# A pair-attention kernel: block transposes on VectorE, scaling on ScalarE, products of four steps at a time

### What does this kernel compute?

```python
ROW, COL = np.triu_indices(40, k=1)
p = x[:, ROW, :]                      # x: 2048 x 40 x 64, f32
q = x[:, COL, :]
inner = p * q                         # 780 pairs of fields
h = jax.nn.relu(jnp.einsum('bpe,he->bph', inner, W1) + b1)
logits = jnp.einsum('bph,oh->bpo', h, W2) + b2
attn = jax.nn.softmax(logits, axis=1)
pooled = jnp.sum(inner * attn, axis=1)
return pooled @ Wl.T + bl
```

### Which lines change?

TensorE's transposes of the chunks and ScalarE's copies of them out of PSUM are gone. The loads put 32-number pieces of the rows side by side, and VectorE transposes blocks of 32 by 32 straight into `xt`. The scaling by Wl moves from VectorE, after step 8n-3, to ScalarE, after step 8n-9; it waits for `xt_ready`, which VectorE raises when `extend` is done, after its step 8n-2. The products of four steps (half of a chunk) come from one instruction for each half of the fields, in place of two steps. W1 is turned by VectorE too, and the first chunk's loads are cut into a small first part and the rest.

```diff
@@ sizes
-    WARM_UP = [12, 12]
+    BLOCK = 32
+    BLOCKS = CHUNK_DUOS * FIELDS // BLOCK
+    GROUP = 4
+    FIRST_BLOCKS = FIRST_DUOS * FIELDS // BLOCK
+    WARM_UP = 24
-        x_rows = [sb(f"x_rows{s}", [P, TT, 2, EMBED]) for s in range(2)]
+        x_rows = [sb(f"x_rows{s}", [P, CHUNK_DUOS * FIELDS]) for s in range(2)]
@@ places in the order of the steps
-        TURN_AT = -13
+        TURN_AT = -6
+        SPREAD_AT = -2
+        SCALE_AT = -9
         GRAM_AT = -5
-        SPREAD_AT = -3
+        turn_after = {n * CHUNK_STEPS + TURN_AT: n for n in range(1, CHUNKS)}
+        spread_after = {n * CHUNK_STEPS + SPREAD_AT: n for n in range(1, CHUNKS)}
+        scale_after = {max(n * CHUNK_STEPS + SCALE_AT, 1 + n): n for n in range(1, CHUNKS)}
@@ loads, blocks of 32 rows by 32 numbers side by side
+        def rows_of(n, half, part, first, last):
+            at = half * EMBED + part * BLOCK
+            to = x_rows[n % 2][at:at + BLOCK, first * BLOCK:last * BLOCK].rearrange("r (c e) -> r c e", e=BLOCK)
+            of = x_chunks[half, n, first * BLOCK:last * BLOCK, part * BLOCK:(part + 1) * BLOCK]
+            return to, of.rearrange("(c r) e -> r c e", r=BLOCK)
...
             for n in range(CHUNKS):
                 if n + 2 < CHUNKS:
-                    sp.wait_ge(slots_filled, count_to("turn", n))
-                    load_chunk(n + 2)
+                    sp.wait_ge(x_turned, n + 2)
+                    load_rows(n + 2)
@@ TensorE
-            def turn_chunk(n):
-                pe.wait_ge(x_loaded[n % 2], 32 * (n // 2 + 1))
-                wait_for_slot("turn", n)
-                for t in range(TT):
-                    last = nc.tensor.transpose(banks_of("turn", n)[:, t * P:(t + 1) * P],
-                                               x_rows[n % 2][:, t, :, :].rearrange("p h e -> p (h e)"), ident[:, :])
-                last.then_inc(slots_filled, 1)
...
-                                w1_block[rows, of:of + QUAD], inner[rows, at:at + HALF], start=True, stop=True,
+                                w1_turned[rows, part * QUAD:(part + 1) * QUAD], inner[rows, at:at + HALF], start=True, stop=True,
@@ ScalarE
-            def copy_turned(n):
-                act.wait_ge(slots_filled, count_to("turn", n))
...
+            def scale_rows(n):
+                act.wait_ge(xt_ready, n + 2)
+                if n == 0:
+                    act.wait_ge(wl_loaded, 2 * 16)
+                else:
+                    act.wait_ge(slots_filled, count_to("gram", n - 1))
+                whole = xt[n % XT_RING][:, :].rearrange("p (d f) -> p d f", f=EXT)
+                nc.scalar.activation(x_scaled[:, :].rearrange("p (d f) -> p d f", f=FIELDS), whole[:, :, 0:FIELDS],
+                                     ACT.Copy, scale=wl_col[:, 0:1]).then_inc(scaled_ready, 1)
...
             for s in range(STEPS):
                 relu(s, 0)
                 relu(s, 1)
-                if s in turn_after:
-                    copy_turned(turn_after[s])
+                if s == 0:
+                    scale_rows(0)
+                if s in scale_after:
+                    scale_rows(scale_after[s])
                 if s in gram_after:
                     copy_gram(gram_after[s])
@@ VectorE
+            def turn(n, first, last):
...
+                nc.vector.transpose(whole[:, duos, 0:FIELDS],
+                                    x_rows[n % 2][:, first * BLOCK:last * BLOCK].rearrange(
+                                        "p (d f) -> p d f", f=FIELDS)).then_inc(x_turned, 1)
...
-            def scale_rows(n):
...
                 if s >= INNER_RING:
-                    dve.wait_ge(slots_filled, count_to("layer", s + 1 - INNER_RING, 1))
+                    dve.wait_ge(slots_filled, count_to("layer", s + GROUP - 1 - INNER_RING, 1))
...
                 for half in range(2):
-                    shifts_to_19(to, at, 2 * STEP_DUOS, xt[n % XT_RING], half)
+                    shifts_to_19(to, at, duos, xt[n % XT_RING], half)
                     if half == 0:
-                        shift_20(to, at, xt[n % XT_RING])
+                        shift_20(to, at, duos, xt[n % XT_RING])
...
             for s in range(STEPS):
                 if s < 2:
                     first_products(s)
-                elif s % 2 == 0:
-                    products(s)
+                elif s == 2:
+                    products(s, 2 * STEP_DUOS)
+                elif s % GROUP == 0:
+                    products(s, GROUP * STEP_DUOS)
...
-                if s in spread_after:
-                    extend(spread_after[s])
-                    scale_rows(spread_after[s])
+                if s in turn_after:
+                    turn(turn_after[s], 0, BLOCKS)
+                if s in spread_after:
+                    extend(spread_after[s], 0, CHUNK_DUOS)
```

More of the change, by code:

```diff
@@ L46, in pair_attention_kernel @@
     CHUNKS_PER_ROUND = ROUND_STEPS // CHUNK_STEPS
-    TT = CHUNK_DUOS * FIELDS // P
-    U = FIELDS // TT
+    BLOCK = 32
+    BLOCKS = CHUNK_DUOS * FIELDS // BLOCK
+    GROUP = 4
     RING = 4
@@ L62, in pair_attention_kernel @@
     GRAM_END = GRAM_PAIRS * FIELDS
-    assert P * TT == CHUNK_DUOS * FIELDS and U * TT == FIELDS and SPAN % TT == 0
-    assert GRAM_END <= BANK and FIELDS <= TILE and TT * P <= 2 * BANK and ROUND_STEPS == QUAD
+    assert BLOCK * BLOCKS == CHUNK_DUOS * FIELDS and BLOCK * FIRST_BLOCKS == FIRST_DUOS * FIELDS
+    assert GRAM_END <= BANK and FIELDS <= TILE and EMBED == 2 * BLOCK and ROUND_STEPS == QUAD
     with ExitStack() as ctx:
@@ L76, in pair_attention_kernel @@
         ident = sb("ident", [P, P])
-        w1_rows = sb("w1_rows", [P, P])
-        w1_block = sb("w1_block", [P, P])
+        w1_rows = sb("w1_rows", [P, HIDDEN])
+        w1_turned = sb("w1_turned", [P, HIDDEN])
         w2_window = sb("w2_window", [P, 2 * QUAD - 1])
@@ L118, in pair_attention_kernel @@
         ident_ready = sem("ident_ready")
-        first_turned = sem("first_turned")
+        x_turned = sem("x_turned")
+        w1_ready = sem("w1_ready")
         w1_loaded = sem("w1_loaded")
+        first_loaded = sem("first_loaded")
         wl_loaded = sem("wl_loaded")
@@ L151, in inner_to @@
         def inner_to(s, half):
-            return 2 + half + (2 * s if s < 2 else 3 * (s // 2) + 2)
-        TURN_AT = -13
+            return 2 + half + (2 * s if s < 2 else 5 if s < GROUP else 3 * (s // GROUP) + 5)
+        TURN_AT = -6
+        SPREAD_AT = -2
+        SCALE_AT = -9
         GRAM_AT = -5
-        SPREAD_AT = -3
         gram_after = {max(n * CHUNK_STEPS + GRAM_AT, 1 + n): n for n in range(CHUNKS)}
-        turn_after = {max(n * CHUNK_STEPS + TURN_AT, 1): n for n in range(1, CHUNKS)}
-        spread_after = {max(n * CHUNK_STEPS + SPREAD_AT, 1 + n): n for n in range(1, CHUNKS)}
-        place = {("turn", 0): 0, ("weights", 0): 1}
+        turn_after = {n * CHUNK_STEPS + TURN_AT: n for n in range(1, CHUNKS)}
+        spread_after = {n * CHUNK_STEPS + SPREAD_AT: n for n in range(1, CHUNKS)}
+        scale_after = {max(n * CHUNK_STEPS + SCALE_AT, 1 + n): n for n in range(1, CHUNKS)}
+        place = {}
         for s in range(STEPS):
@@ L169, in pair_attention_kernel @@
             place["layer", s, 1] = len(place)
-            if s in turn_after:
-                place["turn", turn_after[s]] = len(place)
             if s in gram_after:
@@ L186, in pair_attention_kernel @@
         SUMS_AT = [13, 14]
-        x_chunks = x.rearrange("(h c b) f e -> h c (b f e)", h=2, b=CHUNK_DUOS).rearrange(
-            "h c (p t e) -> h c p t e", p=P, t=TT)
+        x_chunks = x.rearrange("(h c b) f e -> h c (b f) e", h=2, b=CHUNK_DUOS)
         y_dram = y.rearrange("(a r k) o -> r a (k o)", a=2, k=ROUND_DUOS)
+        def rows_of(n, half, part, first, last):
[3 more added lines that the diff above has]
+            return to, of.rearrange("(c r) e -> r c e", r=BLOCK)
         block = ctx.enter_context(nc.Block())
@@ L195, in _, with load_rows @@
         def _(sp):
-            def load_chunk(n):
+            def load_rows(n):
                 for half in range(2):
-                    sp.dma_start(x_rows[n % 2][:, :, half, :], x_chunks[half, n]).then_inc(x_loaded[n % 2], 16)
+                    for part in range(2):
+                        to, of = rows_of(n, half, part, 0, BLOCKS)
+                        sp.dma_start(to, of).then_inc(x_loaded[n % 2], 16)
             def store_gram(n):
@@ L224, in _ @@
             halves = [slice(half * HIDDEN, (half + 1) * HIDDEN) for half in range(2)]
-            sp.dma_start(x_rows[0][:, :, 0, :], x_chunks[0, 0]).then_inc(x_loaded[0], 16)
-            sp.wait_ge(zeroed, 1)
+            for half in range(2):
+                for part in range(2):
+                    to, of = rows_of(0, half, part, 0, FIRST_BLOCKS)
+                    sp.dma_start(to, of).then_inc(first_loaded, 16)
             for rows in halves:
-                sp.dma_start(w1_rows[rows, rows], w1).then_inc(w1_loaded, 16)
```

(73 more changed lines are left out.)

### What did one profiled run look like?

One profiled execution on the slowest core, in us unless ns is written; L12 is line 12 of the kernel. 1 busy time (PEld: TensorE's weight loads), 2 busy tenths in 40 slices (PEclk: granted clock), 3 DMA queues, 4 the chain that ended last, 5 costly groups with the idle time before them and its releaser, 6 DMA issues.

```text
span 1130.7 us, 63330 instructions
## 1 busy us (share of the span) xinstructions
PE 1119.2 (99%) x29021; PEld 558.1 (49%) x29021; DVE 1008.4 (89%) x1169; ACT 982.5 (87%) x1220; POOL 0.7 (0%) x6
## 2 busy tenths in 40 slices
PE   9999999999999999999999999999999999999996
PEld 5544444446444444444454444444544444445453
DVE  8999979799797998979899797997979979799792
ACT  6888888888988989888888888889888888898885
POOL 0000000000000000000000000000000000000000
PEclk9999999999999999999999999999999999999998
DMA  3131221222212221222212213131131221212110
GB/s 76 25 68 30 63 41 27 66 41 55 39 30 63 42 57 35 48 47 40 64 29 52 47 34 70 25 68 35 29 70 30 63 41 26 68 35 58 29 18 31
DMA packets 220375, 51.32 MB, mean 45 GB/s; under 512 B 216016, under 2 KB 216016, under 8 KB 220112
## 3 DMA queue, kind: packets, MB, share of 16 engines
q1 hardware_dynamic: 219456, 47.11, 20.3%
q10 hardware_dynamic: 656, 0.16, 0.1%
HBM read 34.11 MB, written 13.12 MB: 42 GB/s over the span
## 4 chain that ended last, share of the span: by engine, by line
PE 98%; DVE 1%; ACT 0%; issue 0%; POOLq 0%; POOL 0%; DVEq 0%; ACTq 0%
PE slot L300 60%; PE logit_bank L320 30%; PE slot L282 4%; PE slot L269 4%; DVE inner L464 1%; PE logit_bank L329 0%; ACT hidden L391 0%; DVE weighted L529 0%; DVE row_max L515 0%; PE slot L356 0%; DVE x_scaled L452 0%; DVE stats L518 0%; DVE weighted L537 0%; DVE part L592 0%; PE slot L361 0%
## 5 line engine op out<-in xcount | busy, mean ns | idle before, releaser
L391 ACT ACTIVATE hidden<-slot,b_col 128x780 f32<-128x780 f32 x1024 | 876.0, 910 | 117.4 <-PE slot L300 116.7
L464 DVE TENSOR_TENSOR inner<-xt 128x1520 f32<-128x1520 f32 (+1 forms) x514 | 875.5, 1730 | 1.1
L300 PE MATMUL slot<-inner,w_block 64*32 64x390 f32 x16384 | 785.5, 488 | 0.3
L300 PEld LDWEIGHTS slot<-inner,w_block 64*32 64x32 f32 x16384 | 315.7, 107 | 331.6 <-issue 288.6
L320 PE MATMUL logit_bank<-hidden,w_window 64*32 64x390 f32 x8192 | 447.0, 487 | 0.6 <-ACT hidden L391 0.6
L320 PEld LDWEIGHTS logit_bank<-hidden,w_window 64*32 64x32 f32 x8192 | 159.0, 105 | 177.4 <-issue 83.7
L496 DVE COPY logits<-logit_bank 128x780 f32<-128x780 f32 x15 | 14.6, 971 | 83.8 <-PE logit_bank L320 83.8
L457 DVE TENSOR_TENSOR inner<-xt 128x80 f32<-128x80 f32 x256 | 60.1, 235 | 0.0
L374 ACT COPY xt<-slot 128x640 f32<-128x640 f32 (+1 forms) x65 | 44.5, 686 | 14.1 <-PE slot L269 14.1
L269 PEld LDWEIGHTS slot<-ident,x_rows 128*128 128x128 f32 x320 | 34.2, 141 | 40.2 <-issue 40.0
L282 PE MATMUL slot<-xt,x_scaled 64*40 64x40 f32 x4096 | 52.9, 205 | 0.0
(11 more groups left out here) (38 smaller groups left out, 35.3 us busy)
## 6 DMA issues: line engine op xcount, KB each, us to landing
x_rows<-in_r_x SPq DMA_DIRECT2D x127, 160.0 KB, 3.1
gram<-gram_dram SPq DMA_DIRECT2D x32, 400.0 KB, 3.8
gram_dram<-gram_rows SPq DMA_DIRECT2D x512, 12.5 KB
gram_dram<-gram_rows SPq DMA_DIRECT2D x256, 25.0 KB
x_rows<-in_r_x ACTq DMA_DIRECT2D x1, 160.0 KB, 3.4
w_rows<-in_L_rec_W SPq DMA_DIRECT2D x2, 16.0 KB, 2.5
wl_col<-in_L_rec_Wl SPq DMA_DIRECT2D x2, 0.2 KB, 2.3
b_col<-in_L_rec_b SPq DMA_DIRECT2D x2, 0.2 KB, 2.3
```

Of the source, the lines that this page charges most:

```text
L300: last = nc.tensor.matmul(banks[to:to + QUAD, ab * BANK:ab * BANK + HALF], w1_block[rows, of:of + QUAD], inner[rows, at:at + HALF], start= ...
L391: nc.scalar.activation(hidden[s % RING][:, half * PAIRS:(half + 1) * PAIRS].rearrange("p (a n) -> p a n", a=2), banks_of("layer", s, half) ...
L464: nc.vector.tensor_tensor(window_view(inner, to + half * HALF, [[PAIRS, duos], [SPAN, SHIFTS], [1, SPAN]]), window_view(fields, at + half ...
```

### How fast was the old version?

| | |
|---|---|
| median of 3 runs | 1132.5 us (1132.02 to 1132.98) |
| span of the profiled execution | 1130.7 us |
| time of the profiled execution | not listed apart; the three runs took 1132.98, 1132.50 and 1132.02 us |
| PE busy | 1119.2 us (99%) |
| DVE busy | 1008.4 us (89%) |
| ACT busy | 982.5 us (87%) |
| PE in the chain that ended last | 98% |

### Did it help?

Change in run time: +2.6%.

The changed kernel took 1161.39 us (median of 4 runs, 1161.22 to 1164.61), the kernel before 1132.6 us. The ratio is 1.026, with a 95% interval of 1.0245 to 1.0274: 2.6% slower. The profiled execution took 1161.38 us, with a span of 1159.6 us (before: 1130.7 us).

What follows compares the result with a forecast made beforehand. The prediction took TensorE to bound the kernel: 1132.5 us, less 45 for removed transposes, plus 39 for stalls after rounds, plus 8 at the start, gives 1134.5. It said 1136 us, range 1116 to 1156.

Steps and rivals of the forecast that it cites:

- TensorE bounds: Whole kernel: nearly the whole chain is TensorE's own work; its chunk transposes, 0.7 us for each of 64 chunks, are removed.
- 45 us in the sum: TensorE's removed chunk transposes: the saving subtracted for 61 turns; early turns saved at the start are counted in that term.
- A new wait after each round: After each round ScalarE waits 3 us for VectorE's extend before scaling, and TensorE stalls some 2.6 us.
- The path on VectorE: After a round, from 498.07 to 516.3: softmax, four-step products, transpose, four-step products, sums, then extend.
- 15 times 2.6 us, 39 us: TensorE's stall of 2.6 us after each of 15 rounds, added to the time as 39 us.
- The slack of the slots: After a round, TensorE can go on for about 1 us on its slots when ScalarE's relus come late.
- 8 us at the start: At the start the wait for the extend is paid twice, and step 9 comes about 8 us later than before.
- A slower TensorE after its stalls: After the stalls: this, or a longer transpose, would take the time to 1155 us; not in the sum.
- small waits: Waits between engines, priced at nothing in the sum, lean upward; the forecast was therefore raised from 1134.5 to 1136 us.

### Why was the prediction right about the wait and wrong about the time?

**The main cause.** The changed kernel took 1161.4 us in place of 1132.6 because ScalarE now waits for VectorE once a round. The scaling went to ScalarE seven steps ahead of the place where VectorE makes its input ready, with a small copy, the extend. After each round VectorE has no such lead, since it waits for the logits before it goes on. ScalarE waits 2.86 us with the relus behind it, TensorE runs out of PSUM slots and stalls 2.67 us, and in 11 of 15 rounds its clock then halves for 3.4 us. With the extend alone moved ahead by four steps, the kernel took 1093.9 us; with the scaling alone back on VectorE, 1096.5 us. So the change without this wait is 3.2 to 3.5% faster than the kernel before, and the wait with all that follows is worth 65 to 68 us.

**TensorE bounds, and loses 0.7 us of transposes for each chunk: right; 45 us in the sum: slightly high.** A chunk with no wait in it lasts 16.66 us after and 17.35 us before, 0.69 us less. Over 64 chunks that is 44 us. But the sum subtracts 45 us for 61 of them, the other three being in its term for the start; 61 at 0.69 us are 42.1 us.

**A new wait after each round: right in place and size.** It was forecast as 3 us on ScalarE and 2.6 us on TensorE; the trace has 2.86 and 2.67 us. The path on VectorE was forecast at 18.2 us from the copy of the logits to the end of the extend (498.07 to 516.3; its terms add up to 516.1), and took 18.1 us (512.57 to 530.65). The scaling was put at 0.6 us, which is VectorE's time for it; on ScalarE it takes 0.74 us from its start to the next relu's. The transpose was estimated at 0.75 us and takes 0.76 us from its start to that of the next instruction. The Vector Engine (DVE) Microarchitecture Reference of the Trainium skill says (section 3.8) that the block transpose is pipelined to one element per cycle per lane. By that rule it runs at the products' rate, and the trace agrees: 0.76 us for 640 elements, 3.24 us for 3040, which is 1.03 ns for each further element and about 0.1 us fixed.

**15 times 2.6 us, 39 us: somewhat low.** A round without a fall of the clock lasts 69.58 us, and one with no wait at all, with the extend moved, 66.67 us. The wait costs 2.91 us a round, 44 us in all. That is more than the 2.67 us of idle time, which the trace counts from the end of the last matmul: the sixteen matmuls before the stall start at 528.92 us and the next ones at 532.46, 3.54 us later, where without a stall it is 0.65 us. The difference is 2.89 us. The slack of the slots, forecast as about 1 us, was thus 0.7 us: 2.86 us of wait and 0.74 us of scaling, less 2.89 us.

**8 us at the start: right.** TensorE's last score matmuls ahead of the Gram matrices of chunk 2, in step 11, started at 42.44 us in place of 33.95, 8.5 us later. Three transposes fewer between there and the first copy of the logits leave about 6.4 us, and the copy was 6.0 us later than before. With the extend moved it was still 2.4 us later: the start has other costs, which no run took apart.

**The step that failed: the granted clock after a stall was priced at nothing.** A slower TensorE after its stalls stood in the prediction only as what would take the time to 1155 us, and not in the sum. It measured 1.7 us in each of 11 rounds, 18.7 us. The run that tells it from the wait filled the stall with eight dummy matmuls: the wait on ScalarE stayed at 2.85 us, the clock stayed full after every round, and the kernel took 1143.4 us. That is 18.0 us less, and the rounds last 69.6 us. The forecast was a sum of 1134.5 us, rounded up to 1136 for small waits. That sum, plus these 18.7 us, plus 4.7 us for the wait and 2.9 us for the transposes, gives 1160.8 us. Without the falls the time would have lain inside the range, at 1143 us. But the falls alone would have brought the forecast of 1136 us only to 1155, the time that it named for a slower TensorE; the other two terms, low by 7.6 us together, took it past the end of the range at 1156.

The page TensorE: Matmul & The Clock Gate of the Trainium skill describes in its section on HAM oscillation bursts of matmuls parted by waits, with a lowered clock at the start of each burst, and puts the loss at half of the time spent at the low clock. The trace agrees on the loss: 3.4 us at half clock, 1.7 us longer rounds. In 4 of 15 rounds a stall of about the same length brought no fall.

**Rivals.** The loss could have come from the smaller loads (304,564 packets in place of 220,375), from the transposes on VectorE or from the products in lumps of four steps. That is refuted: all three are in the two kernels of 1093.9 and 1096.5 us, which are faster than the kernel before.

### What carries over to other kernels?

When an operation moves to another engine, work out where in its own program the producer stands at that moment, not only how busy it is: here VectorE idled 8.6 us before each softmax and was still 2.9 us late some fifteen microseconds on, because a wait in the middle of its program takes its lead away. Put what another engine waits for as early as its inputs allow; moving one copy of 0.3 us ahead of one group of products was worth 67.5 us. And price a stall of TensorE by what the clock does after it as well: cutting the stall from 2.67 to 1.44 us, with the extend one step earlier, gave back 34 us, about twice what the stall alone accounts for (15 rounds of 1.1 us).

### What did the runs show of the hardware?

- Of 15 stalls of 2.54 to 2.90 us, with TensorE's work before and after dense, 11 were followed by a half clock for 3.4 us and four by nothing, the longest among these four. A stall of 5.02 us at the start was followed by a granted clock of 0.50 as well. A stall of 1.44 us was followed by a full clock in 15 rounds. What decides among nearly equal stalls was not tested.
- Eight matmuls that compute nothing of use, put into each such stall (2.05 us of work), kept the clock at 1.00 in 15 of 15 rounds and made the kernel 18 us faster. Sixteen (3.8 us) kept it too, but cost 1 us a round.
- The scaling of 128x640 numbers took 828 ns on ScalarE, and 548 ns on VectorE in the kernel before.
